# Biases and norm scales laid out on the host, a new order of the steps, and the first expert tile picked from SBUF by one-hot products

**Trace summary.** How to read it: one execution, slowest core, us unless ns; L and a number is a source line. 1 busy time by engine, 2 the same in 40 slices (tenths; PEclk the granted TensorE clock), 3 DMA queues, 4 the chain that set the end, 5 groups by cost and what they waited for, 6 DMA issues and landing times.

```text
span 312.4 us, 7939 instructions; the slowest of 8 cores (299.3 to 312.4 us)
## 1 busy us (share of the span) xinstructions
PE 241.0 (77%) x3137; PEld 179.8 (58%) x3137; DVE 196.3 (63%) x498; ACT 133.8 (43%) x269; POOL 97.7 (31%) x135
## 2 busy tenths in 40 slices
PE   0334898999989788698999788542987999899930
PEld 0213356646866666474547455441986998788920
DVE  1645985287378287956756768778785476677400
ACT  0022362471432745341644676500554647357710
POOL 6880351060002430101000101105255575577441
PEclk9999999999999999957557999955798999799995
DMA  7999208000005605314250844221123243244354
GB/s 157 239 219 248 55 5 179 2 0 4 2 2 146 189 18 165 108 29 132 90 176 12 232 114 128 84 65 36 35 43 49 48 60 49 41 58 58 36 40 64
DMA packets 20153, 26.70 MB, mean 85 GB/s; under 512 B 2280, under 2 KB 15308, under 8 KB 20116
## 3 DMA queue, kind: packets, MB, share of 16 engines
q1 hardware_dynamic: 15700, 21.00, 25.7%
q0 software_dynamic: 3536, 4.63, 10.6%
q10 hardware_dynamic: 880, 0.55, 0.9%
HBM read 22.62 MB, written 4.05 MB: 85 GB/s over the span
## 4 chain that ended last, share of the span: by engine, by line
PE 54%; DVE 15%; DMA 8%; issue 7%; ACT 6%; ACTq 4%; POOL 2%; SPq 1%; another core or an unknown queue 0%; POOLq 0%; DVEq 0%
PE banks L1171 9%; PE banks L1148 8%; PE banks L836 3%; PE banks L902 3%; DMA colrows<-in_L_attn_lnm_b_dram 3%; DVE wexps L1541 3%; PE banks L871 2%; PE banks L893 2%; PE banks L882 2%; PE banks L867 2%; DVE select L1602 2%; DMA wm_in<-in_L_attn_mlp_w_dram 2%; PE banks L1010 2%; PE banks L978 2%; PE banks L919 2%
## 5 line engine op out<-in xcount | busy, mean ns | idle before, releaser
L716 POOL TENSOR_TENSOR rstd<-spread,mhalf 108x3 f32<-108x3 f32 (+1 forms) x8 | 8.3, 1040 | 84.9 <-DVE spread L1410 82.8
L1663 DVE TENSOR_TENSOR he<-he,he 128x384 f16<-128x384 f32 x36 | 19.7, 557 | 22.8 <-ACT he L1351 22.6
L1171 PE MATMUL banks<-wexps,he 128*128 (+1 forms) x324 | 32.8, 260 | 0.0
L1209 ACT ACTIVATE wexps<-stage 128x768 f16<-128x768 f32 (+1 forms) x32 | 23.3, 764 | 16.8 <-DMA stage<-in_L_ffn_W_dram 12.3
L1171 PEld LDWEIGHTS banks<-wexps,he 128*128 128x128 f16 x324 | 27.6, 103 | 2.7 <-issue 0.2
L769 POOL DMA_INDIRECT xg<-z_rows,row_in x18 | 19.1, 1062 | 28.7 <-DVE row_in L1613 26.0
L1541 DVE TENSOR_TENSOR wexps<-stage,wexps 128x576 f16<-128x576 f32 (+2 forms) x32 | 26.4, 847 | 0.3
L1350 ACT ACTIVATE he<-banks 128x384 f32<-128x384 f32 x36 | 17.8, 494 | 16.0 <-PE banks L1148 11.0
L778 POOL DMA_INDIRECT out_dram<-yg,row_out x9 | 17.4, 1931 | 12.4 <-issue 8.2
L849 PE MATMUL banks<-cwrep,prob 112*108 112x192 f32 (+1 forms) x24 | 8.0, 484 | 15.7 <-DMA cwrep<-tok_channel_weights_dram 13.0
L836 PE MATMUL banks<-diag,xn 108*64 108x108 f32 (+1 forms) x108 | 14.4, 362 | 6.4 <-DVE diag L1427 4.5
(11 more groups left out here) (255 smaller groups left out, 535.4 us busy)
## 6 DMA issues: line engine op xcount, KB each, us to landing
xin<-in_x_dram SPq DMA_DIRECT2D x12, 392.0 KB, 13.8
stage<-in_L_ffn_W_dram SPq DMA_DIRECT2D x16, 288.0 KB, 3.5
stage<-in_L_ffn_W_dram SPq DMA_DIRECT2D x8, 384.0 KB, 3.9
stage<-in_L_ffn_W_dram SPq DMA_DIRECT2D x16, 192.0 KB, 3.5
z_rows<-z SPq DMA_DIRECT2D x2, 324.0 KB
wm_in<-in_L_attn_mlp_w_dram SPq DMA_DIRECT2D x1, 576.0 KB, 6.3
other_out<-no_rows SPq DMA_DIRECT2D x1, 576.0 KB, 5.2
out_dram<-hx SPq DMA_DIRECT2D x2, 243.0 KB
```

What stands on the lines that cost most here:

```text
L1171: ins = mm(o, he16[i % NHB][:, a, j // 3, j % 3, :], w[:, b, j * D:(j + 1) * D], start=False, stop=(j == NJ - 1 and m == 2))
L1209: A(dst[0], stage[m % NSLOT][:, 0:n], ACT.Copy).then_inc(split_hi, 1)
L1663: V.tensor_tensor(he16[i % NHB][:, 1, half], he[i % NHB][:, half], he16[i % NHB][:, 0, half], ALU.subtract)\
```

**Starting point.**

| what | before |
|---|---|
| time, median of 3 runs | 315.73 us (312.45 to 315.9) |
| time of the profiled execution | 314.18 us |
| span of its slowest core (core 3) | 312.4 us |
| spans of the cores | 299.3 to 312.4 us |
| mean granted TensorE clock of core 3 | 0.895 |
| PE busy | 241.0 us, 77% |
| DVE busy | 196.3 us, 63% |
| ACT busy | 133.8 us, 43% |
| POOL busy | 97.7 us, 31% |
| chain that ended last: PE, DVE, DMA, issue, ACT | 54%, 15%, 8%, 7%, 6% |
| PE busy from 0 to 23 us, 23 to 50, 50 to 100 | 4.9, 20.2, 46.5 us |
| PE busy from 100 to 150 us, 150 to 200, 200 to 228 | 42.8, 44.3, 14.8 us |

**Computes.**

```python
pooled = x.reshape(Bb, Cc, n, K, n, K).sum(axis=(3, 5))              # tokens of the image, 196, and 128 of text
h = concatenate([einsum('bcij,ce->bije', pooled, channel_weights), txt])
# one block on _layernorm(h):
xn = _ln(x, ln1_g, ln1_b)
qkv = xn @ attn_qkv_w + attn_qkv_b                                   # window attention, 12 heads of 16, window 64
ao = softmax(masked scores) @ v @ attn_proj_w + attn_proj_b
q2, k2, v2 = split(xn @ ssm_qkv_w + ssm_qkv_b)                       # linear attention, causal
so = _ln((num / den) @ ssm_out_w + ssm_out_b, ssm_ln_g, ssm_ln_b)
x2 = x + (ao + so) @ out_w + out_b
y = x2 + gelu(_ln(x2, lnm_g, lnm_b) @ mlp_w1 + mlp_b1) @ mlp_w2 + mlp_b2
h = h + y
# the experts on _layernorm(h): 8 experts, the 2 best of each token
gate = xt @ Wg + bg;  scores, idx = top_k(gate, 2)
y_e = gelu(xt @ W1[e] + b1[e]) @ W2[e] + b2[e]
h = h + sum_e comb[t, e] * y_e[t]
```

**Change tried.** On the host the channel weights, the biases needed as columns, those needed as rows, and the three norm scales are laid side by side, so that four transfers issued by ScalarE bring them; the transposition of the columns on TensorE and its copy are gone. All four engines' lists of steps are new. Of the first expert tile the transposed inputs are made by 24 products of `z16`, which is in SBUF, with the tile's one-hot matrix, ahead of all `meta` products; its gather and its four transpositions are gone. In the lists below only the beginning of ScalarE's and the whole of GpSimd's are shown.

```diff
...
-def early_fusion_moe_kernel(nc, x, txt, cw, ln1_g, ln1_b, qkv_w, qkv_b, proj_w, proj_b,
-                            sqkv_w, sqkv_b, sout_w, sout_b, sln_g, sln_b, out_w, out_b,
-                            mlp_w1, mlp_b1, mlp_w2, mlp_b2, lnm_g, lnm_b,
-                            Wg, bg, W1, b1, W2, b2, out):
+def early_fusion_moe_kernel(nc, x, txt, cw, qkv_w, proj_w, sqkv_w, sout_w, out_w, mlp_w1, mlp_w2,
+                            Wg, W1, b1, W2, b2, columns_in, rows_in, gains_in, out):
...
-        colrows = sb("colrows", [NCR, 128])
...
             act=(
-                "0.tk.0 0.wh.0 0.eA.0 0.ex.0 0.wh.1 0.ex.1 0.sh.0 0.hi.0 0.sh.1 0.hi.1 0.ex.2 0.wh.2 0.ex.3 0.sh.2 1.tk.0 0.va.0 0.va.1 "
-                "0.sh.3 0.va.2 0.sk.0 1.eA.0 0.ep.0 0.oe.0 1.ex.0 1.ex.1 1.hi.0 1.sh.0 1.hi.1 0.hi.2 1.sh.1 0.hi.3 0.cut.0 1.ex.2 1.ex.3 "
-                "1.sh.2 1.va.0 1.sh.3 1.va.1 1.va.2 1.sk.0 0.se.0 1.ep.0 0.ep.1 1.oe.0 0.oe.1 1.hi.2 1.hi.3 0.se.1 1.se.0 0.wh.3 0.wh.4 "
-                "0.ep.2 0.wh.5 1.ep.1 0.oe.2 1.oe.1 0.wh.6 0.cut.1 0.cut.2 0.cut.3 1.se.1 0.se.2 0.eA.1 0.cut.4 0.cut.5 1.ep.2 0.eA.2 1.oe.2 "
...
+                "0.tk.0 0.wh.0 0.eA.0 0.ex.0 0.wh.1 0.wh.2 0.ex.1 0.sh.0 0.hi.0 0.sh.1 0.hi.1 0.ex.2 0.wh.3 0.ex.3 1.tk.0 0.sh.2 0.va.0 "
+                "0.va.1 0.sh.3 0.va.2 0.sk.0 0.cut.0 0.cut.1 1.eA.0 0.ep.0 1.ex.0 0.oe.0 0.hi.2 0.hi.3 1.ex.1 1.hi.0 0.cut.2 0.wh.4 0.cut.3 "
+                "1.sh.0 0.wh.5 1.hi.1 1.sh.1 0.se.0 1.ex.2 1.ex.3 1.sh.2 1.va.0 1.sh.3 1.va.1 1.va.2 1.sk.0 0.ep.1 0.oe.1 1.ep.0 0.se.1 "
+                "1.oe.0 1.hi.2 1.hi.3 1.se.0 0.ep.2 0.oe.2 1.ep.1 1.oe.1 0.se.2 0.eA.1 1.se.1 0.eA.2 0.wh.6 0.cut.4 0.cut.5 0.cut.6 0.cut.7 "
+                "1.ep.2 1.oe.2 0.eA.3 0.cut.8 0.cut.9 1.se.2 0.cut.10 1.eA.1 0.cut.11 0.hxs.0 0.eA.4 0.cut.12 1.eA.2 0.cut.13 0.cut.14 "
...
             pool=(
-                "0.bs.0 0.rs.0 0.wl.1 0.wl.2 0.bs.1 1.rs.0 1.sl.0 0.sl.0 0.sl.1 1.sl.1 1.sl.2 1.sl.3 0.sl.2 0.sl.3 0.wl.3 0.wl.4 0.wl.5 "
+                "0.bs.0 0.rs.0 0.wl.1 0.sl.0 0.wl.2 0.sl.1 0.wl.3 0.bs.1 1.rs.0 1.sl.0 0.sl.2 1.sl.1 1.sl.2 1.sl.3 0.sl.3 0.wl.4 0.wl.5 "
                 "0.wl.6 0.rs.2 0.rs.3 1.rs.2 1.rs.3 0.rs.4 1.rs.4 "))
 
...
                 pool.wait_ge(s.rows_stored, 32)
             pool.wait_ge(cleared, 16)
-            for i in range(NXG):
+            for i in range(1, NXG):
                 gather(i)
...
-                    pe.wait_ge(cw_loaded, 16 * GC)
+                    pe.wait_ge(cw_loaded, 16)
...
-            def turn_columns():
-                pe.wait_ge(setup, NSETUP)
-                pe.wait_ge(colrows_loaded, 16 * NCOLROWS)
-                nc.tensor.transpose(samples[1].bank[3][:, 0:NCR], colrows[:, :], ident[0:NCR, 0:NCR]).then_inc(cols_full, 1)
-
-            def after(n, name, k):
-                if (n, name, k) == (0, "tok", 2):
-                    turn_columns()
-
             run_steps("pe", dict(
                 tok=tok, T=transposed, qk=qk, v=v, sc=sc, pa=pa, pb=pb, at=at, skt=skt, ste=ste, ssm=ssm, sum=sum_,
                 oT=lambda s, r: turned(s, ("o", r), ("o_T", r)), soT=lambda s, k: turned(s, ("so", k), ("so_T", k)),
-                proj=proj, so2=so2, outb=outb, out=out_, hid=hid, yeb=yeb, sec=sec, gate=gate_scores), after)
+                proj=proj, so2=so2, outb=outb, out=out_, hid=hid, yeb=yeb, sec=sec, gate=gate_scores))
 
             def places():
 
...
                              start=(i == 0 and t == 0), stop=(t == ST - 1), skip_group_check=True)
                 ins.then_inc(meta_full, 1)
...
+            def picked(i):
+
+                for s in samples:
+                    pe.wait_ge(s.z16_ready, 1)
+                pe.wait_ge(select_ready, i + 1)
+                for part in range(4):
+                    for t in range(ST):
+                        ins = mm(gT_bank[:, part * SLOT:(part + 1) * SLOT], samples[t // T].z16[:, t % T, part * DA:(part + 1) * DA],
+                                 select[i][:, t, :], start=(part == 0 and t == 0), stop=(t == ST - 1), skip_group_check=True)
+                ins.then_inc(gT_full, 1)
+
             def slots_T(i):
-                pe.wait_ge(gathered[i % NXG], 16 * (i // NXG + 1))
+                pe.wait_ge(gathered[i % NXG], 16 * (i // NXG + (i % NXG > 0)))
                 if i:
                     pe.wait_ge(gT_read, i)
                 o = gT_bank[:, :].bitcast(fp16)[:, i % 2 * 4 * SLOT:(i % 2 + 1) * 4 * SLOT]
...
                 ins.then_inc(y_full, 1)
 
             places()
+            picked(0)
             for group in GROUPS[0:GROUPS_FIRST]:
                 for k in group:
                     meta(k)
 
-            slots_T(0)
             first_layer(0, 0)
             slots_T(1)
             first_layer(0, 1)
...
                 if k == 5:
                     A(s.xT_last[:, 0, :], s.at(("TA", k))[:, 0:L], ACT.Copy).then_inc(s.readsem(("TA", k)), 1)
                     return
+                if s.n == 0 and k == 0:
+                    act.wait_ge(cols_loaded, 16)
                 if k == 3:
                     act.wait_ge(sums_ready, 1)
                 for chunk, name in enumerate((("TA", k), ("TB", k))):
...
                   s.xn[:, :, None, DA:D].to_broadcast((P, T, 2, DB)), ACT.Copy).then_inc(s.z16_hi, 1)
 
             def first_loads():
-                for c in range(GC):
-                    act.dma_start(cwrep[c * 2 * NP:(c + 1) * 2 * NP, :, :],
-                                  cw.rearrange("(g c) d -> c g d", c=GC)[c:c + 1, :, :].to_broadcast((2 * NP, 3, D))).then_inc(cw_loaded, 16)
-                for at, b in ((bv, qkv_b[2 * D:3 * D]), (bv + D, sqkv_b[2 * D:3 * D]), (bsout, sout_b), (bout, out_b), (bm2, mlp_b2), (bgate, bg)):
-                    act.dma_start(brow32[0:33:32, at:at + b.shape[0]], row(b, 2)).then_inc(rows_loaded, 16)
-                for k, bias in enumerate((qkv_b, sqkv_b)):
-                    of_qk = bias[0:2 * D].rearrange("(m d) -> m d", m=2)
-                    act.dma_start(colrows[4 * k:4 * k + 2, :], of_qk[:, 0:DA]).then_inc(colrows_loaded, 16)
-                    for m in range(2):
-                        twice = of_qk[m:m + 1, DA:D].rearrange("m (a d) -> m a d", a=2)[:, :, None, :].to_broadcast((1, 2, 2, 32))
-                        act.dma_start(colrows[4 * k + 2 + m:4 * k + 3 + m, :].rearrange("m (a b d) -> m a b d", a=2, b=2), twice)\
-                            .then_inc(colrows_loaded, 16)
-                act.dma_start(colrows[8:8 + NJ, :], mlp_b1.rearrange("(j p) -> j p", p=128)).then_inc(colrows_loaded, 16)
-                for k, b in enumerate((ln1_b, sln_b, proj_b, lnm_b)):
-                    at = 14 + 2 * k
-                    act.dma_start(colrows[at:at + 1, :], row(b[0:DA])).then_inc(colrows_loaded, 16)
-                    if k < 3:
-                        act.dma_start(colrows[at + 1:at + 2, :].rearrange("o (a d) -> o a d", a=2),
-                                      row(b[DA:D])[:, None, :].to_broadcast((1, 2, DB))).then_inc(colrows_loaded, 16)
-                act.dma_start(colrows[NCR - 1:NCR, :].rearrange("o (a d) -> o a d", a=2),
-                              row(lnm_b[DA:D])[:, None, :].to_broadcast((1, 2, DB))).then_inc(colrows_loaded, 16)
-                act.dma_start(gains[:, 0, :], row(ln1_g, P)).then_inc(gain_loaded[0], 16)
-                act.dma_start(gains[:, 1, :], row(sln_g, P)).then_inc(gain_loaded[1], 16)
-                act.dma_start(gains[:, 2, :], row(lnm_g, P)).then_inc(gain_loaded[2], 16)
-
-            def columns():
-                act.wait_ge(cols_full, 1)
-                A(cols[:, :], samples[1].bank[3][:, 0:NCR], ACT.Copy).then_inc(cols_ready, 1)
-                act.wait_ge(cols_ready, 1)
-
-            def after(n, name, k):
-                if (n, name, k) == (0, "tk", 0):
-                    columns()
+                act.dma_start(cwrep[:, :, :].rearrange("q g d -> q (g d)"),
+                              cw[:, None, :, :].rearrange("c o g d -> c o (g d)").to_broadcast((GC, 2 * NP, 3 * D))).then_inc(cw_loaded, 16)
+                act.dma_start(brow32[0:33:32, :], row(rows_in, 2)).then_inc(rows_loaded, 16)
+                act.dma_start(cols[:, :], columns_in).then_inc(cols_loaded, 16)
+                act.dma_start(gains[:, :, :].rearrange("p k d -> p (k d)"), row(gains_in, P)).then_inc(gains_loaded, 16)
 
             first_loads()
             act.wait_ge(setup, 1 + 2 * GC + 1)
...
             run_steps("act", dict(
                 cut=cut, wh=wh, tk=tk, eA=eA, hi=hi, ex=ex, va=va, sk=sk_, sh=sh, ep=ep, gel=gel, zhi=zhi,
                 oe=lambda s, r: summed(s, ("o", r)), se=lambda s, k: summed(s, ("so", k)),
-                hxs=lambda s, _: save_hx(s, "x2"), hxf=lambda s, _: save_hx(s, "ye")), after)
+                hxs=lambda s, _: save_hx(s, "x2"), hxf=lambda s, _: save_hx(s, "ye")))
 
             def slots_T(i):
 
                 act.wait_ge(gT_full, i + 1)
                 if i >= NZ:
```

(52 more changed lines are left out.)

**After the run.** The edit saved 2.9% of the run time.

The changed kernel takes 305.65 us (median of 4 runs, 303.2 to 306.53) against 314.98 us (312.45 to 315.9): the ratio is 0.9711, with a 95% interval of 0.9659 to 0.9763. It is faster, by about 9 us. Now and then the four cores of one die run at a lower clock than the others; the ratios given here leave such runs out, and where too few runs were left there is none. The page of its slowest core, core 3: the span; the busy times; the chain that ended last, by engine and by what; and transfer queue 10, which holds what ScalarE issues.

What follows compares the result with a forecast made beforehand. TensorE was taken to bound most of the kernel, the change acting where it waits: 2.8 + 3.5 - 1.0 = 5.3 us, plus 1.5 us for the remaining order; 315.7 - 6.8 gives 308.9, predicted 309 us, 8 times in 10 between 302 and 315.

Steps and rivals of the forecast that it cites:

- the start: Up to sample 0's first transposition: one early transfer of bias columns ends the wait, so it comes about 2.8 us sooner.
- the middle: Chain through the MLP weights' load and a cast ahead of the softmax exponentials: about half of 7.0 us back, 3.5 us.
- the loss at the entry: Entry to the experts: 24 products ahead of the meta products make the second gather about 2.8 us later; 1 us lost.
- The wait for the columns of biases: At the start: ScalarE idle 2.99 us for these last small transfers, VectorE 2.77 us for the weight cast behind them.
- the earlier load of the MLP weights: In the middle: wsout cast much earlier, so this load, waiting for its buffer, starts and lands earlier; 3.5 us gained.
- the rest of the order: The new order of the remaining steps, no place named: may add a little, 1.5 us.
- Seven microseconds in a chain of waits: In the middle: MLP weights' load, 5.53 us, and cast ahead of the softmax exponentials, 1.48 us; about half expected back.

**Why the prediction was right in its number and wrong in its sum.**

The prediction was 309 us, 302 to 315, with the likeliest outcome faster by over 2%. The measured 305.65 us lie in the range, on the forecast side. That the number came out is luck: of the terms of its sum, the start went the other way, the middle came by another mechanism, and the loss at the entry was right in kind and too small.

**The main cause.** The new lists of steps are the whole gain. With them alone the kernel took 298.14 us against 314.24, and with the whole change 305.65. They win it in the stretch from the first transposition to the gate scores, 180.3 us before and 164.7 with the lists alone (medians of the cores), and mostly not by taking idle time away: the same 2050 matmuls keep TensorE busy for 157.6 us before and for 144.9 with the lists, because the granted clock is at half (1.2 GHz) for 37.6 us of the stretch before and for 6.5 us after. Only about 3 us of the 15.6 are idle time. That a wait can bring the clock down was tried by adding one to the new lists: 2.35 us of waiting for a repeated exponential, 1.5 us of idle time net, brought the clock to half on all 8 cores and made the stretch 4.5 us longer (169.2 against 164.7 us), and the 24 products behind it took 1.73 us instead of 0.98. The Trainium skill, page TensorE: Matmul & The Clock Gate, section Part 1: The HAM clock gate, has two levels of the clock and says that activity releases the throttle. By that rule the list that keeps TensorE fed gets the higher clock, and the traces agree in direction: TensorE is idle for 22.9 us of the stretch before and for 19.7 with the new lists.

What in the old lists brings the clock down stays open. On core 3 the clock falls at 134 us behind waits of 1.3 us at 106, 1.0 us at 126 and 1.4 us at 132 us; the changed kernel has its own, 1.2 us at 104, 0.7 us at 136 and 1.2 us at 140 us, and there the clock holds. The waits over 0.6 us between 60 and 180 us add up to 8.9 us before and 6.4 us after on that core. But the sum of the waits does not settle it: it is 7.0 us on core 0 with the new lists alone, with 6.2 us of the stretch at half clock, and 7.3 us on core 3 with one cast moved early in the old lists, with 47.3 us at half. No single wait of the old lists was taken away and seen to hold the clock, and that the new order of the products itself matters was not tried.

**Start, up to the first transposition: 2.8 us faster was predicted, 2.8 us slower was measured.** The wait for the columns of biases did vanish, and it was worth what was said: from the last sum over the pixels of sample 0 to the first transposition it is 11.7 us before and 9.0 after (medians of the cores), 8.9 with the new loads alone. The step that failed is the silent one, that all else at the start would stay where it was: that last sum begins 5.5 us later, at 21.0 instead of 15.5 us. The four new loads alone, in the old lists, made the kernel 1.9% slower (319.55 against 314.24 us, ratio 1.0188, interval 1.0105 to 1.0271). Most of it is one load of four: the channel weights, whose source access has 4 as its outermost size, landed at 15.3 us instead of 12.3, and the pixels came late with them. With that load cut into four transfers of the same pieces, the last sum began at 17.2 us, the start ended at 26.3 us instead of 29.9, and the kernel took 302.65 us. That is only 0.8 us ahead of the 27.1 of the kernel before, since the pixels are still 1.7 us later than there; what delays them by that much was not tried, and the norm scales, now issued at 3.1 us instead of 15.3 to 16.3, are one candidate.

The Trainium skill, page DMA: Bandwidth & Descriptors, section Rules for kernel authors, says that an outermost size below 16 confines the whole transfer to at most that many engines. The trace agrees with it: on every core the one transfer reports its landing in four parts, where four transfers report 56, and of the 16 parts of the last pixel transfer of sample 0 the twelfth is not late (15.6 us, and 16.1 with the channel weights in four transfers) while the sixteenth is (20.9 against 17.1 us, medians). The trace does not name the engine of a part.

**Middle: 3.5 us from the earlier load of the MLP weights, 1.5 us from the rest of the order; 16.4 us were measured.** The mechanism named was wrong, not only its size. With the cast of wsout (the weight whose buffer that load waits for) moved early in the old lists, and nothing else, the load was issued 45 us sooner, the wait for the exponentials halved, and the kernel took 315.8 us against 314.72, its lowest run 313.85 against 312.21. Seven microseconds in a chain of waits were not seven microseconds of TensorE's time: TensorE waited 1.29 us there, and other waits behind it remained. And the term "the new order of the rest may add a little, 1.5 us" held nearly all of the outcome, because the sum counted waits only, and never TensorE's clock.

**Entry to the experts: 1 us slower was predicted, about 2.3 us were measured.** The mechanism was right as far as it went, the size too small. The 24 products that pick the first tile's rows out of SBUF took 2.72 us (2.8 was said) and held back the products that give the row numbers. With the first tile gathered again and all else as changed, the expert part is 99.7 us (median) against 102.5. On one core with the gate scores at the same time, the first half of the first expert layer begins 0.6 us earlier with the pick and the second half 2.6 us later. The delay stays, since every later gather hangs on the same row numbers: TensorE waits 5.6 us in all for gathers (median), where it waited 3.7 in the kernel before, and on the slowest core 7.5 instead of 2.6. But TensorE's idle time over the expert part is nearly the same with the pick and without it (25.0 and 25.4 us, medians); the loss shows in its busy time, 78.0 against 74.7 us. Of these 3.3 us the products themselves are 2.1 (2.72 us, and 0.61 saved on four transpositions). For the rest the clock, which the prediction left out, is the likely cause: its low stretch at the entry lasts 27.3 us on all cores of the changed kernel and 20.5 or 23.9 with the tile gathered.

The errors cancelled in part: 5.6 us too good at the start, 11.4 us too little in the middle, 1.3 us too good at the entry, which leaves the medians of the stretches 4.5 us better than the sum said. The time was only 3.35 us below the 309 us of the forecast: on the slowest core, whose expert part lost 3.8 us and not 2.3, the gain was 8.9 us and not 11.3.

**What to carry to other kernels.**

Before a new order of work is priced by the waits it removes, look at the granted clock over the span: where it is at half in a stretch full of matmuls, more may be won than the waits themselves, and the busy time of the same matmuls in the two kernels is the row that shows it. Where loads are merged, compare when each lands and not how many there are, and look at the outermost size of each access: one badly shaped transfer delayed the large ones beside it here. A shortcut that spares the first item of a pipeline should not be put ahead of what all the other items wait for.

**What the runs showed of the hardware.**

- An added wait of 2.35 us (1.5 us of idle time net), some 2 us behind one of 1.23 us on core 0, in a stretch where TensorE is busy for 17.72 of 20 us without it, brought the clock to half on all 8 cores, for 3.4 or 6.8 us. I had thought that such short waits cost only themselves.
- Cores of one run with the same program and the same work fall into different patterns of the clock. In the changed kernel with the channel weights in four transfers, core 4 dropped to half at 137 us for 20.5 us and needed 172.0 us for the middle stretch, the others 163.5 to 166.3 us. That core was the slowest and made the kernel's time.
- 252 KB in one transfer with an outermost size of 4 landed at 15.3 us (median of the cores) in four parts, the same bytes in four transfers at 11.3 us in 56 parts. Beside the one transfer the last four of the 16 parts of a 392 KB pixel transfer had come 5.3 us behind the twelfth (20.9 and 15.6 us, medians), beside the four 1.0 us (17.1 and 16.1 us).
